# Eleven adjacency columns loaded during the edge scatters, node sums read in pieces of five blocks

## The chip, the cores and the metric

The kernel runs on one core of a Trainium2 chip. The metric is device time of one execution in microseconds (us); smaller is better. Five engines work side by side and meet only at semaphores: TensorE (PE, matrix products into the PSUM banks), VectorE (DVE), ScalarE (ACT), GpSimd (POOL) and SyncE (SP, which here only waits and issues transfers). Transfers (DMA) run on 16 engines that all queues share.

## The reference

There are 3125 nodes with 48 features and 103125 edges. A graph smoothing of two layers, a layer norm, a gated message pass over the same edges, and two more layer norms are computed, in float32:

```
deg = segment_sum(ones, r);  dinv = where(deg > 0, rsqrt(deg), 0);  w = dinv[r] * dinv[c]
for _ in range(2):
    x = segment_sum(w[:, None] * x[c], r)
x = layernorm(x0 + x)
gate = silu(edge_attr @ W1.T + b1) @ W2.T + b2 + adapt(emb, src, dst)
msg = gate * x[dst] * (cutoff(distance) * mult[dst])[:, None]
agg = segment_sum(msg, src) / clip(segment_sum(mult[dst], src), 1e-8)
out = layernorm(x + layernorm(x + agg) * gamma + beta)
```

## The kernel before

The nodes are cut into 25 blocks (`NB`) of 125 (`L`). Edges come in 810 chunks of 128 lanes; five chunks are a batch, three batches a turn, so there are 54 turns (`TURNS`).

**The scatter stage** (about 1127 us, L307 and `sort_step`) takes one batch after the other: DVE finds each edge's place among the edges with the same pair of blocks, PE makes its gate, and POOL scatters the records to DRAM (L660, five indirect transfers per batch). Six turns behind the scatters (`LAG`) runs a **shadow**: the keys of groups already scattered are read back (`load_keys`, L505, once a turn, into `kspan`), DVE turns two groups per batch into one-hot tiles (`make_hots`, L1295), PE multiplies them into adjacency counts and transposes them (`shadow`, L918 and L926), ACT copies all to SBUF (L734, L738, L742), and SP stores them in DRAM: the counts in `adj_dram` (L511), the one-hots in `ones_dram` (L515), both in `store_made`. ACT writes into three SBUF buffers in turn (`RING`), so the shadow of a batch waits in L732 until the store of the batch three before it has landed.

There are 325 groups, hence 163 shadow batches (0 to 162). When the last scatters have been ordered, batches 143 to 162 are still to be shadowed; 144 to 162 are the list `TAIL`.

**The tail and pass one.** A column of the adjacency (13 groups, 832 KB, read by `load_col` at L537 from `adj_dram`) is multiplied on PE with the node values `y3` (three bfloat16 parts) by `column` (L958 and L960, 52 matmuls), which adds into the sums of all 25 blocks in banks 0 to 4. Eleven columns (`COLS`) fit in the arena at once. SP works through its steps m of the tail: at m = 3 it loads columns 0 to 10, and at each m from 6 on it first stores batch 139 + m, then loads column 5 + m, for which it waits until PE has finished m − 5 columns. What follows in SP's program waits behind that. PE interleaves one column with each shadow from its own step 4 on (batch 147), 16 in all, and then does the other 9.

**Between the passes** DVE reads the sums of all 25 blocks (`read_sums`, L1356 and L1357), looks in two places whether overflow slots are in use (`over_slots`, `over_done`; with this data none are), scales (L1390) and splits the result into `y3` (`split_y`, L1343 to L1346). PE then clears the same five banks (L944) and runs **pass two**, columns 24 to 0, of which SP loads 14 again.

**After pass two** DVE reads the sums, makes the layer norm (`layer_norm`, L1411 to L1420) and builds the table `t3` of 25 × 81 values in three bfloat16 parts (L1429 to L1431, `split` at L1327 to L1330). The **message stage** (L1007 on, 163 steps) gathers from that table and fills the rest of the span.

## Time and profile before

| what | value |
|---|---|
| time, three runs | 1814.83 us median (1812.93 to 1816.22) |
| the profiled execution | 1812.0 us, span 1810.3 us |
| PE busy | 1380.6 us (76%) |
| DVE busy | 1498.4 us (83%) |
| ACT busy | 1127.5 us (62%) |
| POOL busy | 1141.6 us (63%) |
| DMA | 352.47 MB, mean 195 GB/s |
| granted TensorE clock, mean | 0.891 |

The span is what the profiler recorded from the first to the last instruction; the execution's own time is 1.7 us longer. Busy shares are means over stages with different limits, so the stages have to be read one by one. The granted clock is 1.00 at 2.4 GHz and 0.50 at 1.2 GHz, the two levels between which it goes.

### The profile page before, as it was taken

Reading aid. Unit: us, or ns where it says so; the run is one execution under the profiler, and the core shown is the slowest. Engines: PE = TensorE matmul, PEld = TensorE weight load, DVE = VectorE, ACT = ScalarE, POOL = GpSimd, SP = SyncE. Lnnn points to the kernel's source line nnn. Section 1 sums busy time; section 2 is a strip of 40 time slices with the busy share of each in tenths; the row PEclk is TensorE's granted clock in tenths of the full one; section 3 lists DMA queues with packets and bytes.
Section 4 is the critical chain, followed back from the end, with each engine's and each line's share of the span. In section 5 each row is a group of like instructions: output and inputs, shape, how many; then the busy total and the mean of one; then the engine's idle time right before and its main releaser. Section 6 shows DMA issues by size and latency. Waiting matters only on the chain. (4 is left out here: it accounts for less than half of the span.)

```text
span 1810.3 us, 63984 instructions
## 1 busy us (share of the span) xinstructions
PE 1380.6 (76%) x21084; PEld 1154.3 (64%) x21084; DVE 1498.4 (83%) x6467; ACT 1127.5 (62%) x2282; POOL 1141.6 (63%) x1191
## 2 busy tenths in 40 slices
PE   4886878788787777887887877477738888888880
PEld 4654656666566666665666666477737887887870
DVE  9787999999999999999999999321158888888895
ACT  0232888787778877777878787463006666666660
POOL 7277777777777777777777777700006666666660
PEclk9999898888989888889888888699979999999995
DMA  6598455555655555555555555894746888888851
GB/s 243 192 323 280 145 167 175 170 168 158 176 165 166 171 175 160 163 176 168 163 161 176 165 168 172 304 308 156 266 122 201 245 239 247 244 242 244 243 170 13
DMA packets 276000, 352.47 MB, mean 195 GB/s; under 512 B 46072, under 2 KB 242826, under 8 KB 275844
## 3 DMA queue, kind: packets, MB, share of 16 engines
q1 hardware_dynamic: 241524, 294.33, 53.8%
q10 hardware_dynamic: 7200, 33.95, 5.0%
q0 software_dynamic: 27120, 22.03, 4.1%
q8 instruction: 108, 1.77, 0.4%
q14 instruction: 48, 0.39, 0.1%
HBM read 208.79 MB, written 141.34 MB: 193 GB/s over the span
## 5 line engine op out<-in xcount | busy, mean ns | idle before, releaser
L660 POOL DMA_INDIRECT records<-rec_r,pos_r x810 | 813.2, 1004 | 289.8 <-issue 229.9
L742 ACT ACTIVATE edges_or_nodes<-banks 128x1024 fp8e4<-128x1024 bf16 x325 | 315.0, 1023 | 12.8 <-PE banks L926 12.4
L918 PE MATMUL banks<-keys_or_work 128*128 128x128 bf16 x1300 | 181.1, 297 | 185.9 <-DVE keys_or_work L1295 164.6
L1007 PE MATMUL banks<-arena 125*128 125x81 bf16 x3900 | 260.2, 200 | 76.6 <-DVE banks L1449 45.7
L918 PEld LDWEIGHTS banks<-keys_or_work 128*128 128x128 bf16 x1300 | 135.2, 120 | 283.9 <-DVE keys_or_work L1295 256.7
L1295 DVE TENSOR_TENSOR keys_or_work<-iota_g,kcur 128x1024 bf16<-128x1024 bf16 x325 | 213.2, 697 | 79.5 <-ACT edges_or_nodes L734 28.2
L1217 DVE SCALAR_TENSOR_TENSOR same<-brow_r,room_r,earlier 128x128 bf16<-128x128 f16 x810 | 275.0, 339 | 0.0
L1007 PEld LDWEIGHTS banks<-arena 125*128 125x128 fp8e4 x3900 | 203.9, 96 | 105.8 <-DVE banks L1449 74.7
L675 POOL TENSOR_TENSOR room_or_got<-room_or_got 128x256 f32<-128x256 f32 (+1 forms) x163 | 118.5, 727 | 240.4 <-ACT room_or_got L793 240.4
L1010 PE MATMUL banks<-arena 125*128 125x32 bf16 x3900 | 251.1, 178 | 0.0
L766 ACT ACTIVATE rec_r<-banks,rec_r 128x48 f32<-128x48 f32 x810 | 172.5, 305 | 120.6 <-PE banks L899 120.0
L734 ACT ACTIVATE edges_or_nodes<-keys_or_work 128x1024 fp8e4<-128x1024 bf16 (+1 forms) x163 | 187.0, 1147 | 93.3 <-DVE keys_or_work L1295 56.4
L926 PE MATMUL banks<-ident,keys_or_work 128*128 128x128 bf16 x2600 | 222.7, 253 | 7.1 <-ACT edges_or_nodes L742 7.1
L926 PEld LDWEIGHTS banks<-ident,keys_or_work 128*128 128x128 bf16 x2600 | 207.3, 125 | 11.3 <-ACT edges_or_nodes L742 10.8
L1010 PEld LDWEIGHTS banks<-arena 125*128 125x128 fp8e4 x3900 | 209.2, 97 | 0.0
L1213 DVE TENSOR_SCALAR slane_r<-iota_l,rec_r 128x128 bf16<-128x128 bf16 x810 | 206.7, 255 | 0.0
L681 POOL TENSOR_TENSOR arena<-room_or_got,arena 128x392 bf16<-128x392 f32 (+1 forms) x163 | 146.9, 902 | 82.7 <-ACT arena L806 70.9
L793 ACT ACTIVATE room_or_got<-banks 128x512 f32<-128x512 f32 (+1 forms) x163 | 97.1, 596 | 126.8 <-PE banks L1010 126.8
L899 PE MATMUL banks<-w2b_sb,hid_r 113*128 113x96 f32 x972 | 175.4, 326 | 0.2 <-ACT hid_r L754 0.2
L876 PE MATMUL banks<-attr_r,w1t_sb 104*112 104x384 f32 x324 | 162.4, 589 | 15.4 <-DMA srow_r<-sblk_dram 15.4
L899 PEld LDWEIGHTS banks<-w2b_sb,hid_r 113*128 113x128 f32 x972 | 145.7, 225 | 6.6 <-ACT hid_r L754 0.3
L886 PEld LDWEIGHTS banks<-seen_r,srct_r 25*128 25x128 bf16 x1620 | 61.3, 101 | 97.5 <-DVE seen_r L1246 89.5
(202 smaller groups left out, 2742.3 us busy)
## 6 DMA issues: line engine op xcount, KB each, us to landing
arena<-ones_dram SPq DMA_DIRECT2D x325, 192.0 KB, 2.9
ones_dram<-edges_or_nodes SPq DMA_DIRECT2D x162, 384.0 KB
records<-blank ACTq DMA_DIRECT2D x50, 663.0 KB, 7.3
arena<-records SPq DMA_DIRECT2D x325, 102.0 KB, 3.1
arena<-adj_dram SPq DMA_DIRECT2D x39, 832.0 KB, 7.2
brow_r<-bucket_dram SPq DMA_DIRECT2D x162, 160.0 KB
edges_or_nodes<-records SPq DMA_DIRECT2D x54, 465.0 KB
adj_dram<-keys_or_work SPq DMA_DIRECT2D x162, 128.0 KB
```

What stands on the lines that cost most here:

```text
L660: pool.indirect_dma_start(reach, bass.IndirectOffsetOnAxis(ap=pos_r[:, r, c:c + 1], axis=0), rec_r[:, r, c, :], None).then_inc(stored[r], 16)
L734: nc.scalar.activation(wide_s[:, k, 0:of, 0:GROUP * LANES].rearrange("p u (s l) -> p u s l", s=GROUP), hot[:, 2 * k:2 * k + of, 0, :, :].r ...
L742: nc.scalar.activation(wide_s[:, k, p, GROUP * LANES:], turned_ps(p), ACT.Copy, saturate=False).then_inc(S["turn_copied"], 1)
L766: nc.scalar.activation(rec_r[:, r, c, 0:FEAT], gate_ps[:, c % HALF, c // HALF, :], ACT.Copy, scale=rec_r[:, r, c, FEAT:FEAT + 1]).then_inc ...
L899: last = nc.tensor.matmul(gate_ps[:, j, :, :], hid_r[:, k, j * LANES:(j + 1) * LANES], w2b_sb[:, :], start=True, stop=True, skip_group_che ...
L918: last = nc.tensor.matmul(counts_ps[:, PAIR_G * p + t // 2, :], hot[:, 2 * k + p, 1, :, t // 2 + t % 2 * 2], hot[:, 2 * k + p, 0, :, t // ...
L926: last = nc.tensor.transpose(turned[:, a, t, :], hot[:, 2 * k + p, a, :, t], ident[:, :])
L1007: nc.tensor.matmul(got_ps(m)[:, i, t, 0:TW], hot_t[0:L, u, 1, t, :], t3[:, p, j * TW:(j + 1) * TW], start=(p == 0), stop=(p == 2), skip_gr ...
L1010: last = nc.tensor.matmul(got_ps(m)[:, i, t, TW:GW], hot_t[0:L, u, 0, t, :], s3[:, p, b * EMB:(b + 1) * EMB], start=(p == 0), stop=(p == 2 ...
L1213: ins = V.tensor_scalar(slane_r[:, k, c, :], iota_l[:, :], rec_r[:, r, c, FEAT + 1:FEAT + 2], None, ALU.is_equal)
L1217: V.scalar_tensor_tensor(same[:, c, :], brow_r[:, k, c * LANES:(c + 1) * LANES], room_r[:, k, c, 0:1], earlier[:, :], ALU.is_equal, ALU.mu ...
L1295: V.tensor_tensor(hot[:, g, :, :, :], iota_g[:, :, :].rearrange("p (o l) s -> p o l s", o=1).to_broadcast([LANES, 2, LANES, GROUP]), keys. ...
```

## The change

- **Loads during the scatters.** In turns 10 to 33 SP issues, behind the third batch of each turn, one transfer of six groups (`feed_and_fill`, 128 × 1536 bfloat16, 384 KB) from `adj_dram` into the place where columns 0 to 10 will be read. The one-hot blocks `blocks_r` move behind that place in the arena. The eleven loads at m = 3 and their wait for the last scatter are gone, as is the rest of what their place had to wait for.
- **Order in the tail.** PE's first column comes after its step 2 (batch 145) instead of step 4, so 18 are interleaved and 7 follow. SP's loads of columns 11 to 23 begin at m = 5 instead of 6. DVE makes the one-hots of batch 144 before the degree arithmetic and those of batch 145 before the root comes back; the others still follow `split_y`.
- **Pieces between the passes.** Pass two adds into banks 5, 6, 7, 3 and 4. ACT reads the low sums of five blocks at a time (`low_put`), DVE adds the high sums (`read_piece`) and scales and splits these five blocks (`split_piece`), in the order of pass two; PE clears banks 5 to 7 at once, 3 and 4 when two pieces have been read, and starts on a piece's columns when it is there. The overflow check is one instead of two on DVE.
- **After pass two** ACT reads the low sums of 15 and then 10 blocks, DVE adds the high ones. The 33 values per node of `t3` that don't depend on the sums are made during pass two; `t3` lies where the records' keys were, no longer in the arena.

```diff
+PRE_FIRST, PRE_TURNS = HEAD + 2, 24
...
+            def feed_and_fill(it, k, odd, times):
+                feed(it, k, odd, times)
+                if k == RING - 1:
+                    for r in range(RING):
+                        hold(adj_stored[r], 16 * (it - LAG - 3))
+                    sp.dma_start(pre_r[:, bass.ds((it - PRE_FIRST) * pre_w, pre_w)],
+                                 adj_dram[:, bass.ds((it - PRE_FIRST) * pre_w, pre_w)]).then_inc(S["pre_in"], 16)
...
-                if m == 3:
-
-                    sp.wait_ge(S["deg_done"], TURNS * RING)
-                    sp.wait_ge(S["pos_made"], TURNS * RING)
-                    for j in range(COLS):
-                        load_col(j, j, 0)
-                if 6 <= m < 6 + NB - 1 - COLS:
-                    j = COLS + m - 6
+                if 5 <= m < 5 + NB - 1 - COLS:
+                    j = COLS + m - 5
                     load_col(j, j % COLS, j - COLS + 1)
...
+                act.wait_ge(S["col_done"], NB * (layer + 1))
+                over_slots(act, layer, copy_over, over_added)
+                for first, at, of in (LAST_SUMS if layer else [(SUMS[0][g], 5 * g, 1) for g in PIECES]):
+                    if layer:
+                        act.wait_ge(S["parts_made"], 6)
+                    nc.scalar.activation(y_low[:, at:at + 5 * of, :].rearrange("p (k r) f -> p k r f", k=of), sums_in(first, of)[1], ACT.Copy).then_inc(S["low_put"], 1)
...
-                if m == 4:
+                if m == 2:
                     pe.wait_ge(S["parts_made"], 1)
                     pe.wait_ge(S["gate_put"], BATCH * RING * TURNS)
                     clear_sums(range(5))
-                if m >= 4:
+                if m >= 2:
                     column(0, done)
...
-                    pe.wait_ge(S["parts_made"], 2)
-                    clear_sums(range(5))
+                    pe.wait_ge(S["adj_copied"], BATCHES)
+                    pe.wait_ge(S["turn_copied"], ALL)
+                    clear_sums((5, 6, 7))
+                    pe.wait_ge(S["piece_read"], 2)
+                    clear_sums((3, 4))
                     for i in range(NB):
+                        if i % 5 == 0:
+                            pe.wait_ge(S["parts_made"], 2 + i // 5)
                         column(1, i)
...
+            def read_piece(g):
+
+                hi, low = sums_in(SUMS[0][g], 1)
+                mine = t_a[:, 5 * g:5 * g + 5, :]
+                dve.wait_ge(S["low_put"], PIECES.index(g) + 1)
+                V.tensor_tensor(mine.rearrange("p (k r) f -> p k r f", k=1), hi, y_low[:, 5 * g:5 * g + 5, :].rearrange("p (k r) f -> p k r f", k=1), ALU.add).then_inc(S["piece_read"], 1)
+
+            def split_piece(g):
+
+                mine, scale = t_a[:, 5 * g:5 * g + 5, :], n1[:, 2, 5 * g:5 * g + 5]
+                low, parts = y_low[:, 5 * g:5 * g + 5, :], [y3b[:, 5 * g:5 * g + 5, i, :] for i in range(3)]
+                dve.wait_ge(S["piece_read"], PIECES.index(g) + 1)
+                link(V.tensor_tensor(mine, mine, scale.rearrange("p (b a) -> p b a", a=1).to_broadcast([L, 5, FEAT]), ALU.mult))
+                link(V.tensor_copy(parts[0], mine))
+                link(V.tensor_tensor(low, mine, parts[0], ALU.subtract))
+                link(V.tensor_copy(parts[1], low))
+                V.tensor_tensor(parts[2], low, parts[1], ALU.subtract).then_inc(S["parts_made"], 1)
...
-            wide = t_b[:, :].rearrange("p (b w) -> p b w", w=TW)
-            link(V.tensor_tensor(wide[:, :, 0:FEAT], h_sb[:, :, :], nb(mult_sb[:, :]), ALU.mult))
-            link(V.tensor_copy(wide[:, :, FEAT:FEAT + 1], mult_sb[:, :].rearrange("p (b a) -> p b a", a=1)))
-            link(V.tensor_copy(wide[:, :, FEAT + 1:TW], nemb[:, :, EMB:2 * EMB]))
-            split(t3, TW, t_b[:, :], t_c[:, :])
-            dve.wait_ge(S["parts_made"], 3)
+            link(V.tensor_tensor(tb3, h_sb[:, :, :], nb(mult_sb[:, :]), ALU.mult))
+            link(V.tensor_copy(t3b[:, 0, :, 0:FEAT], tb3))
+            link(V.tensor_tensor(tc3, tb3, t3b[:, 0, :, 0:FEAT], ALU.subtract))
+            link(V.tensor_copy(t3b[:, 1, :, 0:FEAT], tc3))
+            V.tensor_tensor(t3b[:, 2, :, 0:FEAT], tc3, t3b[:, 1, :, 0:FEAT], ALU.subtract).then_inc(S["parts_made"], 1)
+            dve.wait_ge(S["parts_made"], 7)
```

How the instructions stand on three engines shows in their order. Lines of the changed kernel have other numbers: 511, 515, 505 and 537 are there 530, 534, 524 and 570.

On SP, in the first steps of the tail (m = 2 to 4), the kernel before has:

```order
L511 DMA adj_dram<-keys_or_work 128x512 [waits adj_copied]
L515 DMA ones_dram<-edges_or_nodes 128x1536 [waits hot_copied,turn_copied]
L505 DMA edges_or_nodes<-records 128x6x155 [waits stored4,stored3,stored5,stored2,kcur_made,stored1,stored0]
L511 DMA adj_dram<-keys_or_work 128x512 [waits adj_copied]
L515 DMA ones_dram<-edges_or_nodes 128x1536 [waits hot_copied,turn_copied]
L537 DMA arena<-adj_dram 128x3328 [waits adj_stored1,adj_stored0,adj_stored2,pos_made,deg_done]
L537 DMA arena<-adj_dram 128x3328 [waits adj_stored2,adj_stored1,adj_stored0] x10
L511 DMA adj_dram<-keys_or_work 128x512 [waits adj_copied]
L515 DMA ones_dram<-edges_or_nodes 128x1536 [waits hot_copied,turn_copied]
```

In the changed kernel the same place, through m = 5 and the keys of the next turn, reads:

```order
L524 DMA edges_or_nodes<-records 128x6x155 [waits stored4,stored3,stored5,stored2,kcur_made,stored1,stored0]
L530 DMA adj_dram<-keys_or_work 128x512 [waits adj_copied]
L534 DMA ones_dram<-edges_or_nodes 128x1536 [waits hot_copied,turn_copied]
L530 DMA adj_dram<-keys_or_work 128x512 [waits adj_copied]
L534 DMA ones_dram<-edges_or_nodes 128x1536 [waits hot_copied,turn_copied]
L530 DMA adj_dram<-keys_or_work 128x512 [waits adj_copied]
L534 DMA ones_dram<-edges_or_nodes 128x1536 [waits hot_copied,turn_copied]
L570 DMA arena<-adj_dram 128x3328 [waits adj_stored2,col_done,adj_stored1,adj_stored0]
L524 DMA edges_or_nodes<-records 128x6x155 [waits stored4,stored3,stored5,stored2,kcur_made,stored1,stored0]
```

The eleven column loads behind the store of m = 3 are gone, and the first load that waits for `col_done` stands one step (two stores) earlier.

On DVE, behind the last step of the scatter stage, the kernel before has:

```order
L1270 TENSOR_TENSOR pos_r<-calc 128x5 [waits dstep]
L1332 TENSOR_SCALAR n<-banks 125x25 [waits nodes_in,deg_done,pos_made]
L1333 TENSOR_SCALAR n<-banks 125x25 [waits step]
L1335 RECIPROCAL n<-n 125x25 [waits root_done]
L1336 TENSOR_TENSOR dinv<-n 125x25 [waits step]
L1348 TENSOR_TENSOR t_a<-x_sb,dinv 125x1200 [waits step]
L1343 CAST room_or_got<-t_a 125x25x48 [waits step]
```

The changed kernel has there:

```order
L1326 TENSOR_TENSOR pos_r<-calc 128x5 [waits dstep]
L1337 CAST kcur<-edges_or_nodes 128x24 [waits hot_made,kspan_in0,pos_made]
L1337 CAST kcur<-edges_or_nodes 128x24
L1351 TENSOR_TENSOR keys_or_work<-iota_g,kcur 128x1024 [waits turn_done,hot_copied,adj_done,kcur_made]
L1351 TENSOR_TENSOR keys_or_work<-iota_g,kcur 128x1024
L1382 TENSOR_SCALAR n<-banks 125x25 [waits nodes_in,deg_done]
L1383 TENSOR_SCALAR n<-banks 125x25 [waits step]
L1351 TENSOR_TENSOR keys_or_work<-iota_g,kcur 128x1024 [waits hot_copied,turn_done,adj_done]
L1351 TENSOR_TENSOR keys_or_work<-iota_g,kcur 128x1024
L1387 RECIPROCAL n<-n 125x25 [waits root_done]
```

Four one-hot tiles and the key copies now stand ahead of the scaling and splitting that PE's first column waits for.

On DVE, behind pass one, the changed kernel has, where L1356 to L1346 stood (the branch for overflow slots lies ahead of these rows and isn't taken):

```order
L1440 TENSOR_TENSOR t_a<-banks,room_or_got 125x240 [waits low_put] x2
L1447 TENSOR_TENSOR t_a<-t_a,n 125x240 [waits piece_read]
L1448 CAST room_or_got<-t_a 125x5x48 [waits step]
L1449 TENSOR_TENSOR room_or_got<-t_a,room_or_got 125x240 [waits step]
L1450 CAST room_or_got<-room_or_got 125x5x48 [waits step]
L1451 TENSOR_TENSOR room_or_got<-room_or_got 125x5x48 [waits step]
```

Seven instructions on 240 elements now stand between the end of pass one and the first part that PE can use, where there were seven on 1200.

## Rows read from the trace of the kernel before

**Rows 1.** Windows by stage: length, busy us (x instructions) per engine, PEclk, DMA, GB/s.

```profile
200.00:1127.00 927.00, 734.21 (x7832) 582.33 (x7830) 869.26 (x4708) 740.00 (x1533) 708.28 (x706) 0.86 0.57 169
1127.00:1165.80 38.80, 13.23 (x121) 11.97 (x122) 18.82 (x40) 18.05 (x26) 30.86 (x27) 0.59 0.87 315
1165.80:1242.20 76.40, 63.43 (x1133) 58.07 (x1132) 17.25 (x33) 50.18 (x60) 11.11 (x9) 0.91 0.84 276
1242.20:1260.20 18.00, 17.90 (x526) 17.77 (x523) 0.06 (x1) 1.37 (x3) 0.00 (x0) 1.00 0.25 88
1260.20:1274.50 14.30, 2.33 (x9) 0.94 (x10) 12.24 (x11) 0.00 (x0) 0.00 (x0) 0.67 0.00 0
1274.50:1325.20 50.70, 45.33 (x1300) 44.56 (x1298) 1.85 (x3) 0.00 (x0) 0.00 (x0) 0.99 0.63 239
1325.20:1350.70 25.50, 0.00 (x0) 0.00 (x1) 22.50 (x19) 0.22 (x1) 0.00 (x0) 0.59 0.70 214
```

**Rows 2.** Timeline of SP's queue in the tail.

```profile
1129.96 5.63 SPq L537 DMA_DIRECT2D arena<-adj_dram  x11
...
1146.40 10.52 SPq L511 DMA_DIRECT2D adj_dram<-keys_or_work  x1
...
1170.64 0.34 SPq L537 DMA_DIRECT2D arena<-adj_dram  x1
...
1189.80 0.39 SPq L515 DMA_DIRECT2D ones_dram<-edges_or_nodes  x1
```

**Rows 3.** Timelines of DVE, ACT and PE in the tail.

```profile
1136.95 1.41 DVE L1346 TENSOR_TENSOR room_or_got<-room_or_got 125x1200 bf16<-125x1200 f32 x1
...
1138.58 3.75 DVE L1295 TENSOR_TENSOR keys_or_work<-iota_g,kcur 128x1024 bf16<-128x1024 bf16 x6
...
1199.19 1.10 ACT L734 ACTIVATE edges_or_nodes<-keys_or_work 128x1024 fp8e4<-128x1024 bf16 x1 [2.99 <-issue]
...
1241.40 0.63 PE L918 MATMUL banks<-keys_or_work 128*128 128x128 bf16 x4
```

**Rows 4.** Section 6 of the page: transfers, KB each, median us to landing.

```profile
arena<-adj_dram SPq DMA_DIRECT2D x39, 832.0 KB, 7.2
...
edges_or_nodes<-records SPq DMA_DIRECT2D x54, 465.0 KB
adj_dram<-keys_or_work SPq DMA_DIRECT2D x162, 128.0 KB
...
ones_dram<-edges_or_nodes SPq DMA_DIRECT2D x162, 384.0 KB
```

**Rows 5.** Windows with full DMA engines, in the scatter stage and in the tail.

```profile
120.00:140.00 20.00, 15.98 (x104) 10.11 (x103) 17.60 (x108) 6.92 (x27) 15.42 (x16) 1.00 1.01 331
...
1180.00:1190.00 10.00, 7.26 (x149) 6.48 (x148) 2.21 (x7) 6.24 (x8) 0.00 (x0) 1.00 1.02 331
```

**Rows 6.** Waits in 300 to 1100 us: us in total, times, longest.

```profile
SPq L496 <- DVE same L1217: 303.0, 117, 3.9
...
POOL records L660 <- DVE pos_r L1270: 17.3, 47, 1.1
```

**Rows 7.** Groups of POOL in 120 to 140 and 400 to 600 us: busy, mean ns.

```profile
L660 POOL DMA_INDIRECT records<-rec_r,pos_r x16 | 15.7, 980 | 4.9 <-issue 4.9
...
L660 POOL DMA_INDIRECT records<-rec_r,pos_r x154 | 154.4, 1003 | 46.9 <-issue 43.0 <-DVE pos_r L1270 4.0
```

**Rows 8.** Timeline of DVE between the passes.

```profile
1264.73 0.18 DVE L1389 TENSOR_TENSOR n<-dinv 125x25 f32<-125x25 f32 x1 [1.75 <-issue]
...
1266.39 1.40 DVE L1343 CAST room_or_got<-t_a 125x1200 bf16<-125x1200 f32 x1
```

**Rows 9.** ACT's copy of 512 elements from PSUM, groups in 1170 to 1241 us.

```profile
L738 ACT ACTIVATE keys_or_work<-banks 128x512 bf16<-128x512 f32 x14 | 8.2, 582 | 3.1 <-PE banks L918 3.1
```

**Rows 10.** Timeline of DVE after pass two.

```profile
1330.15 1.41 DVE L1422 TENSOR_TENSOR t_a<-keys_or_work,dinv 125x1200 f32<-125x1200 f32 x1 [2.05 <-issue]
...
1342.93 0.59 DVE L1431 COPY keys_or_work<-nemb 125x800 f32<-125x800 f32 x1
```

More of the change, by code:

```diff
@@ L270, in carve @@
             return view if dt == F32 else view.bitcast(dt)
+        used[0] = PRE_TURNS * TURN_G * PAIR_G * LANES // 2
         blocks_r = carve(LANES, 2 * RING * 2 * BATCH * NB // 2, BF16).rearrange("p (u a c b) -> p u a c b", u=2 * RING, a=2, c=BATCH)
+        pre_w = TURN_G * PAIR_G * LANES
+        pre_r = both[:, 0:PRE_TURNS * pre_w]
         used[0] = 0
@@ L342, in build, with turn_pairs @@
         block = ctx.enter_context(nc.Block())
+        def turn_pairs(engine, body, first, last):
+            with engine.Fori(0, (last - first) // 2) as i:
+                for half in range(2):
+                    for k in range(RING):
+                        body(i * 2 + first + half, k, half, i + first // 2)
         def turns(engine, body):
@@ L349, in turns @@
                     body(it, k, it % 2, it // 2)
-            with engine.Fori(0, (TURNS - HEAD) // 2) as i:
-                for half in range(2):
-                    for k in range(RING):
-                        body(i * 2 + HEAD + half, k, half, i + HEAD // 2)
+            turn_pairs(engine, body, HEAD, TURNS)
         def batch_before(it, k, odd, times):
@@ L527, in feed @@
                     store_made(*of)
-            turns(sp, feed)
+            def feed_and_fill(it, k, odd, times):
[5 more added lines that the diff above has]
+                                 adj_dram[:, bass.ds((it - PRE_FIRST) * pre_w, pre_w)]).then_inc(S["pre_in"], 16)
+            for it in range(HEAD):
+                for k in range(RING):
+                    feed(it, k, it % 2, it // 2)
+            turn_pairs(sp, feed, HEAD, PRE_FIRST)
+            turn_pairs(sp, feed_and_fill, PRE_FIRST, PRE_FIRST + PRE_TURNS)
+            turn_pairs(sp, feed, PRE_FIRST + PRE_TURNS, TURNS)
             def load_col(j, slot, use):
@@ L1316, in _ @@
             sort_step(TURNS, 0, TURNS % 2, TURNS // 2, front=False)
+            for it, k in TAIL[:1]:
+                make_hots(it, k, it % 2, it // 2)
             dve.wait_ge(S["deg_done"], TURNS * RING)
@@ L1420, in layer_norm @@
                 link(V.tensor_tensor(v3, v3, nb(n1[:, 3, :]), ALU.mult))
-            link(V.tensor_tensor(t_a[:, :, :], acc[:, :, 0:FEAT], nb(dinv[:, :]), ALU.mult))
-            all_landed(dve, wide_stored)
+            for i, (first, at, of) in enumerate(LAST_SUMS):
+                dve.wait_ge(S["low_put"], 6 + i)
+                link(V.tensor_tensor(t_a[:, at:at + 5 * of, :].rearrange("p (k r) f -> p k r f", k=of), sums_in(first, of)[0],
+                                     y_low[:, at:at + 5 * of, :].rearrange("p (k r) f -> p k r f", k=of), ALU.add))
+            link(V.tensor_tensor(t_a[:, :, :], t_a[:, :, :], nb(dinv[:, :]), ALU.mult))
             link(V.tensor_tensor(h_sb[:, :, :], t_a[:, :, :], x_sb[:, :, :], ALU.add))
```

142 lines of the change are left out of this document (83 added, 59 removed).

## The prediction

> **What bounds the kernel now.** I read the windows by stage first [rows 1]. The scatter stage (927 of the 1810.3 us from 200 us on) has DVE busy 94% with the DMA engines at 0.57. The waits there say the same: DVE waits for no other engine, POOL waits for DVE's `pos_r` 47 times, and SP spends 303.0 us waiting for DVE's ranking [rows 6]. So 6.5 us a batch is DVE's pace, with POOL close behind: its indirect transfers cost 1003 ns each plus 0.30 us of fixed issue, 5 × 1.31 = 6.5 us too [rows 7] (the same 0.30 stands there 154 times, 46.9 us). The edit touches neither engine's program there.
>
> What it touches are the next six windows, 223.4 us long. From 1127 to 1165.8 PE is busy 13.2 of 38.8 us. SP issues eleven column loads at 1129.96, and the next thing one sees is a store whose issue alone takes 10.52 us at 1146.40 [rows 2]: 11 × 832 KB = 9.37 MB [rows 4] go ahead of every store of the tail, at 315 GB/s in the mean [rows 1]. That is 30 us in which ACT can't get a buffer back.
>
> From 1170.64 us (column 0 done: the L537 issued there is the one that waits for it) to 1241.40 (last shadow on PE) 14 steps of a shadow and a column take 5.05 us each [rows 2, 3]. Two things agree in that pace. One is a chain: the store of batch 150, behind a column load, is issued at 1189.80, and ACT starts batch 153, which needs that buffer, at 1199.19 after 2.99 us of waiting [rows 2, 3]. SP's store is itself held until PE has done a column, so the chain goes round in three steps: about 1 us on SP, 7 to 9 us to landing, 4 us on ACT, 3 us on PE, 15 us. The other is the bytes: column 832 + stores 128 + 384 + a third of the keys' 465 KB make 1499 KB, 1.535 MB [rows 4], and at the 331 GB/s of a window with full engines [rows 5] that is 4.64 us. PE itself needs less: busy 63.4 us in the window [rows 1], less 4.8 us for clears and column 0 (1165.8 to 1170.6), over 14 steps, is 4.2 us.
>
> **Term 1, the tail and pass one.** DVE gets four one-hot tiles ahead of its split, at six in 3.75 us 2.5 us, and the keys' two small copies, some 0.3 us. The split's last operation, which starts at 1136.95 and ends at 1138.4 [rows 3], moves about 3.0 us later, to 1141.4. PE has shadowed batches 144 and 145 by then, at ACT's pace of 50.2 us for 15 batches, 3.3 us [rows 1]. Clears and column 0 took 4.8 us before (1165.8 to 1170.6); the same again gives column 0 at 1146.2 where it was at 1170.6: 24.4 us earlier, with 17 instead of 15 steps still to come.
>
> The step pace afterwards is the term that I can only bound. At its step m SP now waits for m − 4 columns, the last of which PE does after the shadow of batch 140 + m; it was 141 + m. So the store of batch 140 + m, which stands behind, is held one step less, and the chain of 15 us goes round in four steps, 3.8 us. It no longer binds. PE's own 4.2 us is the lower bound (4.0 as estimate for a clock of 1.00 instead of 0.91, half of it the column: 18.0 / 9 = 2.0 us [rows 1]); the bytes' 4.64 us are the upper one, but for the 13 steps that carry a column load only, and with one step of slack at either end. I take 4.4 us over all 17 steps, between the two: 1146.2 + 74.8 = 1221.0, plus 7 columns × 2.0 = 14.0, is 1235.0. Before it was 1260.2. **Term 1: −25.2 us**; by 4.0 us a step −32, by 5.05 −14.
>
> The Trainium skill (DMA: Bandwidth & Descriptors, section Bandwidth) gives about 358 GB/s as what HBM allows a core. By it the step's bytes would take 4.29 us, 0.35 us less than by the row; no window of this mix reached it, and the row decides.
>
> **Term 2, between the passes.** Now 14.3 us: 4.5 us to L1389, of which 1.75 is idle for two overflow checks and the rest two reads of all sums, then 0.2, five operations like L1343 at 1.40 and a few hundredths between them, 7.2 us, and PE's clears for the rest, 2.3 us [rows 1, 8]. After it: DVE's small product and one check (0.9 us, half of the 1.75; the whole 1.75 as upper bound), beside which ACT does its check and then a copy of 240 elements, 0.38 us. No row has that form, but 512 elements take 0.58 [rows 9], so it lies between 0.27 (in proportion) and 0.58. Then DVE adds a piece and the next, 0.31 us each, and splits in five operations: 1.40 us is 1200 elements [rows 8], so 240 are 0.28 plus about 0.05 us, 1.6 us in all. Sum 0.1 + 0.9 + 0.4 + 0.6 + 1.6 = 3.6, with semaphores 4.0 us. PE's clears of banks 5 to 7 lie beside this, those of 3 and 4 (0.9 us) start when the second piece is read and end before the first part is there. **Term 2: −10.3 us** (−8.5 by the upper values). The four other pieces cost 1.9 us each, and PE has 5 × 2.0 us of columns before it wants the next: hidden. If that cover were gone it would be 7.6 us.
>
> **Term 3, after pass two.** Before, 5.0 us from the last column to L1422 [rows 1, 10]. After: check 0.9, ACT's 720 elements 0.8 by rows 9 (DVE waits), DVE's 720 and 480 by L1343's rate 0.9 and 0.6: 3.3 us, −1.7. The table: from a small copy of 0.2 us ahead of L1431 to the end it was 1350.7 − 1342.7 = 8.0 us [rows 1, 10]; four operations on 1200 elements remain. The casts write 48 of every 81 places; the same form at L1343 took 1.40 us [rows 8], four times 1.43 is 5.7, −2.3. If the two casts ran as L1431 does (800 elements in 0.59 [rows 10], 0.9 for 1200), it would be −3.3. **Term 3: −3.9 us** (−2.5 to −5). What moves into pass two is 5 us of small work on DVE, which idles there for 48.8 of 50.7 us [rows 1].
>
> L1431 and L1343 differ by a factor of 1.6 per element though both have one source in SBUF. The Trainium skill (VectorE: DVE Perf Modes, What auto-detection actually checks) asks that the outermost dimensions of source and destination be both even or equal, which a 25 × 32 to 25 × 32 copy meets and a cast of 1200 in one run to 25 × 48 doesn't: by that rule the table's casts stay at 1.40 us, and the rows above agree.
>
> **Term 4, the scatter stage.** Added are 24 transfers of 393 KB, 1.2 us of full engines in a turn of 19.6, six per cent more on 0.57. SP has the time to issue them (it waits 303 of 800 us [rows 6]) and their waits are for stores two turns old. The keys behind them are wanted a turn later. POOL is the one with no slack, but at 331 GB/s its transfer took 980 ns, not more than the 1003 at 169 GB/s [rows 1, 5, 7]. **Term 4: 0**, up to +5 (0.2 us a turn).
>
> **Pass two** keeps its 25 columns and 14 loads: 50.7 us, ±2, perhaps 1 us less as its first matmuls no longer follow a gap at clock 0.67 [rows 1].
>
> **Sum.** −25.2 − 10.3 − 3.9 = −39.4 us. The profiled execution's own time is 1812.0 (span 1810.3 and 1.7 around it), so 1772.6; the median of three lies 2.8 above that execution, so **1775 us**.
>
> **The rivals.**
> - *The pace stays.* If the 5.05 us a step are the DMA queues' and not the chain's (the bytes per step are unchanged, and 276 GB/s at a share of 0.84 [rows 1] is not far from full), then 1146 + 17 × 5.05 + 14 = 1246 and the total is −28: 1787 us. For it: the stores stand behind the column's bytes in any order. Against: a window at 331 leaves 8%.
> - *PE's pace.* If the slack of four buffers takes up the bytes and only PE counts, 4.0 us a step: 1228, −46 in all, 1769 us.
> - *Pass two starves.* The pieces come too late or PE waits at a piece, term 2 shrinks to 0: 1785 us. Nothing in the rows makes a piece cost 10 us.
> - *The early loads slow the scatters.* Each one's 1.2 us is exposed on DVE or POOL: +28 us, 1803. From 1.65 us a turn on (24 × 1.65 = 39.6) the change is slower than before; that needs more than the transfer's own length, so it would have to be POOL's scatters falling back behind them so far that DVE waits for `stored`; at 2 us a turn it is +48, 1823 us. Rows 7 speak against it.
> - *The early loads come late or don't relieve the stores:* PE's first column waits for `pre_in`. The last of them is issued at turn 33 of 54, some 400 us ahead; I give it nothing.
>
> **How the numbers follow.** Forecast (1771 to 1782) 0.50; PE's pace 0.15; the pace stays 0.21; pass two starves 0.05; scatters slowed but still a gain 0.06; slowed into a loss 0.03. Faster than 1811.2 (0.2%, about what a measurement of this kernel tells from no change) is all but the last: 0.95; same 0.02; slower 0.03. The range for 8 in 10 takes in the forecast and both other paces, 1765 to 1790.
>
> **What would show it.** Column 0 near 1146 and no store issue of 10 us: right on the tail's start. A step pace of 4.2 to 4.6 with the DMA share above 0.9 there; at 5 the first rival. A gap of 4 to 5 us between the last L960 and the first one of pass two, with `low_put` released 1.4 us after it. Casts of 1.4 us into `t3`. A turn of 19.6 us with and without an early load. Wrong it would be if the granted clock, 0.91 there [rows 1], fell in the denser tail: at the lower level (0.5) all the way PE's 4.2 us could double.

## The result and the profile after

The changed kernel takes 1764.01 us (median of four runs, 1763.22 to 1764.90), the kernel before beside it 1813.95 us (1812.93 to 1816.22): a ratio of 0.9723, with an interval of 0.9706 to 0.974. That is 49.9 us less where 39.4 had been forecast, and 1 us below the low end of the range. The profiled execution took 1763.91 us, with a span of 1762.2 us; against the span of 1810.3 us before that is 48.1 us less, and the ledger below goes by these two.

The stages of the changed kernel by windows, which answer to [rows 1] (columns as there). The stretches are, in order: from the last scatter's ranking to the first column, the steps with a column load, the last shadows, the last eight columns, the gap between the passes, pass two, and the stretch up to the first gather:

```profile
1128.40:1142.40 14.00, 8.43 (x112) 6.89 (x110) 13.66 (x23) 11.32 (x14) 11.25 (x10) 0.70 0.27 93
1142.40:1193.70 51.30, 45.76 (x919) 43.01 (x917) 17.71 (x34) 39.49 (x47) 29.32 (x24) 1.00 1.02 358
1193.70:1208.50 14.80, 14.19 (x302) 13.68 (x301) 2.25 (x6) 14.16 (x17) 0.00 (x0) 1.00 0.77 284
1208.50:1223.70 15.20, 15.14 (x428) 14.72 (x425) 0.00 (x0) 2.21 (x4) 0.00 (x0) 1.00 0.29 103
1223.70:1228.10 4.40, 1.41 (x5) 0.34 (x5) 2.79 (x9) 1.42 (x5) 0.00 (x0) 1.00 0.01 2
1228.10:1280.30 52.20, 47.82 (x1300) 47.34 (x1300) 17.91 (x35) 0.00 (x0) 0.00 (x0) 0.93 0.62 232
1280.30:1302.00 21.70, 0.15 (x5) 0.04 (x2) 19.13 (x18) 1.46 (x3) 0.00 (x0) 0.58 0.81 251
```

Three things are to be seen. The second row is the tail: PE is busy 89% at a granted clock of 1.00, and the DMA share is 1.02 at 358 GB/s, where before the clock was 0.91 and the DMA engines stood at 0.84 and 276 GB/s. The gap is 4.4 us where it was 14.3. And pass two takes 52.2 us, in 47.8 of which PE is busy.

SP's timeline in the tail, which answers to [rows 2] (start, duration, queue, line, transfer); L570 is the column load, L530 and L534 are the two stores that stand behind it:

```profile
1142.42 0.34 SPq L570 DMA_DIRECT2D arena<-adj_dram  x1
...
1143.44 1.45 SPq L530 DMA_DIRECT2D adj_dram<-keys_or_work  x1
1144.99 0.43 SPq L534 DMA_DIRECT2D ones_dram<-edges_or_nodes  x1
1146.02 0.34 SPq L570 DMA_DIRECT2D arena<-adj_dram  x1
1146.42 0.63 SPq L530 DMA_DIRECT2D adj_dram<-keys_or_work  x1
1147.14 0.89 SPq L534 DMA_DIRECT2D ones_dram<-edges_or_nodes  x1
1149.63 0.35 SPq L570 DMA_DIRECT2D arena<-adj_dram  x1
...
1193.71 0.35 SPq L570 DMA_DIRECT2D arena<-adj_dram  x1
```

The first L570 is the one that waits for column 0: done at 1142.4 us, before at 1170.64. The last row is the thirteenth load; between the thirteen lie twelve intervals of 4.27 us in the mean. No store is late behind a burst: the longest issue among the stores up to 1165 us took 1.53 us, where one took 10.52 us before.

Forty us out of the tail in windows of 10 us:

```profile
1153.00:1163.00 10.00, 8.22 (x162) 7.53 (x159) 2.05 (x4) 7.64 (x10) 8.16 (x7) 1.00 1.06 356
1163.00:1173.00 10.00, 7.96 (x157) 7.26 (x155) 4.39 (x8) 7.12 (x10) 7.90 (x7) 1.00 1.04 384
1173.00:1183.00 10.00, 8.49 (x162) 7.50 (x160) 2.85 (x6) 7.61 (x9) 4.79 (x4) 1.00 1.06 358
1183.00:1193.00 10.00, 9.79 (x219) 9.47 (x217) 3.43 (x7) 8.69 (x11) 0.00 (x0) 1.00 1.04 402
```

The mean of the four is 375 GB/s. The 331 GB/s of [rows 5], from which the prediction took the price of a byte, was no ceiling. The kernel before shows that as well, in a place that the prediction did not use, the column loads of its pass two:

```profile
1285.00:1295.00 10.00, 8.33 (x246) 8.21 (x243) 0.00 (x0) 0.00 (x0) 0.00 (x0) 1.00 1.01 402
```

DVE's and ACT's timeline between the passes (the idle time before an instruction and what ended it stand in brackets), which answers to [rows 8]:

```profile
1224.95 1.42 ACT L820 ACTIVATE room_or_got<-banks 125x240 f32<-125x240 f32 x5 [14.24 <-issue]
```

```profile
1223.73 0.18 DVE L1432 TENSOR_TENSOR n<-dinv 125x25 f32<-125x25 f32 x1 [22.14 <-PE banks L998]
1225.35 0.72 DVE L1440 TENSOR_TENSOR t_a<-banks,room_or_got 125x240 f32<-125x240 f32 x2 [1.44 <-ACT room_or_got L820]
1225.99 0.40 DVE L1447 TENSOR_TENSOR t_a<-t_a,n 125x240 f32<-125x240 f32 x1
1226.42 0.40 DVE L1448 CAST room_or_got<-t_a 125x240 bf16<-125x240 f32 x1
```

ACT's first piece starts 1.2 us after the last column. An operation on 240 elements takes 0.40 to 0.41 us.

DVE after pass two, which answers to [rows 10]:

```profile
1281.98 1.60 DVE L1499 TENSOR_TENSOR t_a<-banks,room_or_got 125x720 f32<-125x720 f32 x2 [34.97 <-ACT room_or_got L820]
1283.62 1.41 DVE L1501 TENSOR_TENSOR t_a<-t_a,dinv 125x1200 f32<-125x1200 f32 x1
...
1296.17 1.40 DVE L1507 CAST edges_or_nodes<-keys_or_work 125x1200 bf16<-125x1200 f32 x1
1297.61 1.41 DVE L1508 TENSOR_TENSOR keys_or_work<-keys_or_work,edges_or_nodes 125x1200 f32<-125x1200 f32 x1
1299.06 1.41 DVE L1509 CAST edges_or_nodes<-keys_or_work 125x1200 bf16<-125x1200 f32 x1
```

The stretch takes 21.7 us where it took 25.5.

**The ledger, by the two spans.** Scatter loop −1.4 us (last `pos_r` at 1128.28 instead of 1129.72), tail and pass one −35.0 (from there to the end of pass one: 95.4 us instead of 130.4), gap −9.9, pass two +1.5, after pass two −3.8, message stage +0.6: −48.0.

### The profile page after: what moved, and what is told of

Same layout as the page of the kernel before. It is cut to its first block and busy times, and to the rows that moved or that the text cites. A ratio compares the mean times of both kernels' runs of the same rounds, so it can differ in the third digit from the quotient of the medians.

```text
span 1762.2 us, 64042 instructions
## 1 busy us (share of the span) xinstructions
PE 1371.5 (78%) x21084; PEld 1149.0 (65%) x21084; DVE 1500.9 (85%) x6494; ACT 1130.0 (64%) x2289; POOL 1143.1 (65%) x1191
## 5 line engine op out<-in xcount | busy, mean ns | idle before, releaser
L687 POOL DMA_INDIRECT records<-rec_r,pos_r x810 | 814.7, 1006 | 287.6 <-issue 230.5
L769 ACT ACTIVATE edges_or_nodes<-banks 128x1024 fp8e4<-128x1024 bf16 x325 | 315.1, 1023 | 13.6 <-PE banks L961 13.3
L1056 PE MATMUL banks<-edges_or_nodes,arena 125*128 125x81 bf16 x3900 | 261.3, 201 | 72.3 <-DVE banks L1527 46.1
L1056 PEld LDWEIGHTS banks<-edges_or_nodes,arena 125*128 125x128 fp8e4 x3900 | 204.5, 96 | 101.5 <-DVE banks L1527 74.5
L761 ACT ACTIVATE edges_or_nodes<-keys_or_work 128x1024 fp8e4<-128x1024 bf16 (+1 forms) x163 | 187.4, 1150 | 61.7 <-DVE keys_or_work L1351 49.3
L1059 PEld LDWEIGHTS banks<-arena 125*128 125x128 fp8e4 x3900 | 210.0, 97 | 0.0
```

The source lines that it names most:

```text
L687: pool.indirect_dma_start(reach, bass.IndirectOffsetOnAxis(ap=pos_r[:, r, c:c + 1], axis=0), rec_r[:, r, c, :], None).then_inc(stored[r], 16)
L761: nc.scalar.activation(wide_s[:, k, 0:of, 0:GROUP * LANES].rearrange("p u (s l) -> p u s l", s=GROUP), hot[:, 2 * k:2 * k + of, 0, :, :].r ...
L769: nc.scalar.activation(wide_s[:, k, p, GROUP * LANES:], turned_ps(p), ACT.Copy, saturate=False).then_inc(S["turn_copied"], 1)
L1056: nc.tensor.matmul(got_ps(m)[:, i, t, 0:TW], hot_t[0:L, u, 1, t, :], t3[:, p, j * TW:(j + 1) * TW], start=(p == 0), stop=(p == 2), skip_gr ...
L1059: last = nc.tensor.matmul(got_ps(m)[:, i, t, TW:GW], hot_t[0:L, u, 0, t, :], s3[:, p, b * EMB:(b + 1) * EMB], start=(p == 0), stop=(p == 2 ...
```

## The experiments

Eleven kernels ran. The kernel before ran beside each; its median was 1815.67 us for the first four, 1812.90 for the next four and 1811.55 for the last three, so ratios to it are what compares across them. Next to the ratio I give the **tail length** of the profiled execution: from DVE's last `pos_r` to DVE's first instruction after pass one. It leaves out the end of the scatter loop, which lay anywhere between 1122.5 and 1132.8 us in these thirteen profiles, with and without early loads. The loop's −1.4 us therefore shows no effect.

| kernel | median us | ratio to before | tail length us |
|---|---|---|---|
| before | 1813.95 | 1 | 130.4 |
| changed | 1764.01 | 0.9723 (0.9706 to 0.974) | 95.4 |
| e1: loads a step earlier | 1782.47 | 0.981 (0.9776 to 0.9844) | 114.1 |
| e2: loads a step later | 1763.65 | 0.970 (0.9672 to 0.9728) | 93.5 |
| e3: first columns in the tail | 1780.88 | 0.979 (0.9752 to 0.9828) | 110.1 |
| e4: tail in the order of before | 1791.78 | 0.9862 (0.9834 to 0.989) | 122.1 |
| e5: half the bytes | 1753.80 | 0.9665 (0.9649 to 0.9681) | 89.9 |
| e6: no third part | 1760.91 | 0.9713 (0.9693 to 0.9734) | 90.5 |
| e7: both | 1748.92 | 0.9635 (0.9617 to 0.9653) | 81.8 |
| e9: pieces alone | 1797.57 | 0.9908 (0.9883 to 0.9933) | 130.3 |
| e10: before, loads a step later | 1793.45 | 0.9901 (0.9871 to 0.993) | 116.1 |
| e11: as e4, loads a step later | 1768.79 | 0.9751 (0.9719 to 0.9783) | 102.9 |
| e8: early loads four times | 1763.18 | 0.9717 (0.9687 to 0.9747) | 99.9 |

The theories at the start: **chain** (a store held behind a column load, its landing, ACT's copy, PE's shadow and column, and with that the load three steps on; three steps for one way round before, four after), **bytes** (the 1.535 MB of a step), and **PE** (its own work per step).

### e1, the loads one step earlier

```diff
-                if 5 <= m < 5 + NB - 1 - COLS:
-                    j = COLS + m - 5
+                if 4 <= m < 4 + NB - 1 - COLS:
+                    j = COLS + m - 4
```

> The changed kernel with SP's thirteen loads of the tail one step earlier: the bytes and PE's work are the same, but a load, and the store queued behind it, is again held until PE has done the column of one step later, as in the kernel before. Theory 'chain' (the buffer's way round: held store, landing, ACT, PE, 15 us, was what made the step 5.05 us, and it went from three steps to four): the step goes from 4.12 back to about 5.0 us over 14 to 16 steps, 13 to 15 us more, 1777 to 1779 us. Theory 'bytes' (the step was and is as long as its 1.535 MB take) and theory 'PE' (PE's 3.6 to 3.8 us of work a step and what it waits for ACT): the step stays at 4.1 us and the time within 2 us of the changed kernel's 1764.

Measured: 0.981 instead of 0.9723, which is some 16 us more, and a tail 18.7 us longer. The mean interval between column loads is 5.72 us (1143.17 to 1211.85 us, twelve intervals) where it is 4.27 in the changed kernel. SP's timeline shows the chain:

```profile
1143.17 0.34 SPq L570 DMA_DIRECT2D arena<-adj_dram  x1
...
1146.77 0.35 SPq L570 DMA_DIRECT2D arena<-adj_dram  x1
...
1150.38 0.34 SPq L570 DMA_DIRECT2D arena<-adj_dram  x1
1150.78 0.53 SPq L530 DMA_DIRECT2D adj_dram<-keys_or_work  x1
1151.41 0.44 SPq L534 DMA_DIRECT2D ones_dram<-edges_or_nodes  x1
1156.84 0.35 SPq L570 DMA_DIRECT2D arena<-adj_dram  x1
...
1166.34 0.35 SPq L570 DMA_DIRECT2D arena<-adj_dram  x1
...
1169.96 0.34 SPq L570 DMA_DIRECT2D arena<-adj_dram  x1
...
1173.58 0.34 SPq L570 DMA_DIRECT2D arena<-adj_dram  x1
...
1183.69 0.35 SPq L570 DMA_DIRECT2D arena<-adj_dram  x1
```

Three loads come 3.6 us apart, which is PE's pace, and then there is a hole of about 10 us: the three buffers are gone at once and come back at once. One way round, piece by piece (the store of the one-hots, ACT's first and last copies of the batch three later, PE's transposes of the batch behind it):

```profile
1167.99 0.58 SPq L534 DMA_DIRECT2D ones_dram<-edges_or_nodes  x1
1175.82 1.10 ACT L761 ACTIVATE edges_or_nodes<-keys_or_work 128x1024 fp8e4<-128x1024 bf16 x1 [6.14 <-issue]
1177.31 1.93 ACT L769 ACTIVATE edges_or_nodes<-banks 128x1024 fp8e4<-128x1024 bf16 x2
1179.29 1.90 PE L961 MATMUL banks<-ident,keys_or_work 128*128 128x128 bf16 x16 [0.63 <-ACT edges_or_nodes L769]
```

It begins with the load issued at 1166.34, behind which the store stands. ACT has waited 6.1 us when it gets the buffer, 7.8 us after the store's issue. PE's column follows the transposes, and the load that waits for this column is the one at 1183.69, three loads on: 17.35 us, or 5.8 a step. Same bytes, same matmuls, one step less of slack. Chain is shown; bytes and PE alone are not enough for this kernel.

### e2, the loads one step later

The diff is that of e1 with 6 in place of 4.

> The changed kernel with the thirteen loads one step later: the chain goes round in five steps. If some of the four-step chain is still in the 4.12 us (ACT waits 11.4 us in all for a buffer there), the step falls toward PE's 3.7 us: up to 16 x 0.4 = 6 us less, 1758. If bytes or PE set it, no change: within 1.5 us of 1764.

Measured: 0.970 against 0.9723 with overlapping intervals, a tail 1.9 us shorter: no difference that can be told. ACT's waits for a buffer fall (6.1 us instead of 11.4 between 1142 and 1215 us), but nothing follows from it. With four steps the chain is no longer what holds the pace.

### e3, the first columns loaded in the tail

```diff
-            turn_pairs(sp, feed_and_fill, PRE_FIRST, PRE_FIRST + PRE_TURNS)
-            turn_pairs(sp, feed, PRE_FIRST + PRE_TURNS, TURNS)
+            turn_pairs(sp, feed, PRE_FIRST, TURNS)
...
+                if m == 3:
+                    for i in range(PRE_TURNS):
...
+                        sp.dma_start(pre_r[:, i * pre_w:(i + 1) * pre_w],
+                                     adj_dram[:, i * pre_w:(i + 1) * pre_w]).then_inc(S["pre_in"], 16)
```

> The changed kernel with its 24 early loads issued in the tail in one go (at SP's step 3, where the kernel before had its eleven column loads), the loop as before, all else as changed. Theory 'burst' (9.4 MB ahead of the tail's stores held ACT and PE back): at 358 GB/s they take 26 us, column 0 is done at about 1142 + 18 = 1160 instead of 1142.4, part of the delay is made up by shadows that still run on free buffers; total 12 to 20 us more than 1764. Rival 'order' (the earlier first column came from the order of one-hot tiles, split and shadows, and not from where the bytes went): within 3 us of 1764. It also shows what the early loads cost in the scatter loop: if the loop ends at 1128.3 here as in the changed kernel, nothing.

Measured: 0.979, about 12 us more than the changed kernel; the tail is 14.7 us longer. Its waits between 1128 and 1165 us (engine, line, what was waited for: sum, times, longest):

```profile
DVE keys_or_work L1356 <- PE banks L966: 15.8, 1, 15.8
ACT edges_or_nodes L766 <- DMA ones_dram<-edges_or_nodes: 14.9, 1, 14.9
PEld banks L1001 <- DMA arena<-adj_dram: 13.8, 1, 13.8
```

One store lands late behind the burst and ACT waits 14.9 us for its buffer; PE waits 13.8 us for its first column. Burst is shown. With the rest of the change in place, moving these bytes into the loop is worth about 12 us, less than a quarter of the whole.

### e4 and e11, the order of the tail as before

e4 puts DVE's one-hots of batches 144 and 145 back behind `split_y`, PE's first column back to its step 4 and SP's loads back to m = 6. e11 is e4 with the loads from m = 7.

```diff
-            for it, k in TAIL[2:]:
+            for it, k in TAIL:
                 make_hots(it, k, it % 2, it // 2)
...
-                if m == 2:
+                if m == 4:
...
-                if m >= 2:
+                if m >= 4:
...
-                if 5 <= m < 5 + NB - 1 - COLS:
-                    j = COLS + m - 5
+                if 6 <= m < 6 + NB - 1 - COLS:
+                    j = COLS + m - 6
```

> The changed kernel with the order of the tail as before on DVE (split before all the one-hot tiles), on PE (first column at its fifth shadow) and on SP (loads from its step 6), the early loads and the pieces kept. Theory 'chain': the three-step chain is back, column 0 is done near 1150 and 14 steps of 5.05 us follow, then 10 columns of 1.8: pass one ends at 1238.6 instead of 1223.7, about 15 us more, 1779. Theories 'bytes' and 'PE': 1150 + 14 x 4.12 + 18 = 1225.6, 2 us more, 1766.

> The changed kernel with the order of the tail as before on DVE and PE (split ahead of all one-hot tiles, first column at the fifth shadow) but with SP's loads from its step 7, so that the chain goes round in four steps. With the loads from step 6 it was 28 us over the changed kernel. Theory 'two terms' (late first column 10 us, chain the rest): about 10 to 14 us over the changed kernel, 1775. Rival 'all of the 28 is the late start': about 1790 again.

Measured: e4 0.9862 and a tail of 122.1 us, 26.7 longer than that of the changed kernel. The 15 us that I had expected were too few (by the ratios it is 25): column 0 was done at 1154.9 instead of near 1150, and the way round was 16.5 us (5.49 us a step, 1154.88 to 1220.80 us in twelve intervals), not 15. e11, one number away from it, is at 0.9751 with a tail of 102.9 us: 19.2 of the 26.7 us are the chain, 7.5 the late first column (25.0 us after the last `pos_r` instead of 14.1). By the ratios they are 20 and 5 us, and the 5 lie within the noise. "Two terms" holds, in other shares than expected, and "all is the late start" falls.

### e10, the kernel before with its loads one step later

```diff
-                if 6 <= m < 6 + NB - 1 - COLS:
-                    j = COLS + m - 6
+                if 7 <= m < 7 + NB - 1 - COLS:
+                    j = COLS + m - 7
```

> The kernel before with its thirteen loads of the tail one step later and nothing else: a held store waits one column less, so that the chain goes round in four steps instead of three. Theory 'chain' (three steps for a way round of 15 to 17 us were the bound of the 5.05 us a step, with 276 GB/s of bytes not yet full): 14 steps fall from 5.05 to the bytes' 4.2 us, 12 us less than before, 1802. Rival 'bytes even there' (the burst's backlog and full queues set the pace): within 2 us of before.

Measured: 0.9901, 18 us less than before, and a tail 14.3 us shorter, with no other line touched; 12 had been expected. After its burst the loads come every 4.02 us (1163.05 to 1211.30 us, twelve intervals). Chain is what bound the kernel before.

### e5, e6 and e7, what binds the changed tail

```diff
+                part_of = PAIRS * LANES // of
-                sp.dma_start(col_r[:, slot, :, :].rearrange("p q l -> p (q l)"),
-                             adj_dram[:, j * PAIRS * LANES:(j + 1) * PAIRS * LANES])
+                sp.dma_start(col_r[:, slot, :, :].rearrange("p q l -> p (q l)")[:, 0:part_of],
+                             adj_dram[:, j * PAIRS * LANES:j * PAIRS * LANES + part_of])
...
-                    load_col(j, j % COLS, j - COLS + 1)
+                    load_col(j, j % COLS, j - COLS + 1, 2)
...
+                    if layer == 0 and i < NB - 1:
+                        continue
                     last = nc.tensor.matmul(sums[:, FEAT:2 * FEAT], col_r[0:L, slot, q, :], ...
```

The first two parts are e5: each of the thirteen loads leaves out the second half of its column, and every matmul stays. The last is e6: the matmuls of the third part are left out in pass one, but for the last column, and every byte stays. Both together are e7.

> The changed kernel with the thirteen column loads of the tail moving only the first half of each column (416 instead of 832 KB; the other half of these slots keeps the counts of an older column, so the sums of pass one are not the reference's; left out is only the transfer, every matmul is done). Theory 'bytes' (1.535 MB a step at 358 GB/s, 4.29 us, is what holds the step at 4.12): the step falls to PE's and ACT's own 3.5 to 3.7 us, 16 x 0.5 = 7 to 9 us less, 1756. Theory 'PE' (PE's work a step and its waits for ACT's copy of the same shadow): the step stays, within 2 us of 1764.

> The changed kernel without the matmuls of the third part in pass one (the lowest part of the values is left out of the sums, but for the last column's): a column takes PE about 0.6 us less of its 1.79. Theory 'PE': the step falls by it, 16 x 0.55 + 8 x 0.6 = 13 us less, 1751. Theory 'bytes': only the eight columns after the last shadow become shorter, 5 us less, 1759.

> The changed kernel with half the bytes of the thirteen loads and without pass one's third part (both of the above left out). Theory 'PE': as without the third part alone, 1751. Theory 'bytes' with PE close behind: the step falls to ACT's 3.3 us, 16 x 0.8 + 5 = 18 us less, 1746.

Measured, against the changed kernel, by the ratios and by the tail of the one profile each:

| kernel | by the ratios | by the tail |
|---|---|---|
| e5: half the bytes | −10.5 us | −5.5 us |
| e6: no third part | −1.8 us, within the noise | −4.9 us |
| e7: both | −16.0 us | −13.6 us |

The sizes are thus known to a few us only. Of e6's 4.9 us, 3.2 come behind the last shadow, which is half a one (12.3 us instead of 15.5); the steps before it are hardly shorter (from SP's first load in the tail to that shadow 64.8 us, in the changed kernel 65.9). So bytes bind the steps with a load, with PE right behind. Windows of 1150 to 1190 us, e5 first, then e6:

```profile
1150.00:1190.00 40.00, 37.70 (x780) 36.50 (x778) 15.36 (x30) 35.77 (x42) 25.59 (x21) 1.00 1.02 329
```

```profile
1150.00:1190.00 40.00, 29.89 (x441) 26.94 (x439) 12.69 (x25) 31.07 (x36) 23.82 (x19) 0.91 1.05 372
```

With half the bytes PE is busy 94% of the time. Without the third part PE idles a quarter of it, while the DMA engines go on at a share of 1.05 and 372 GB/s. The 13 us that I had given to "PE" were refuted by e6, and the 18 us for "bytes with PE close behind" were 13.6 to 16 in e7, where ACT, busy 36.45 of the same 40 us, was the busiest engine.

### e8, the early loads four times

```diff
+                    for u in range(3):
+                        sp.dma_start(spare_dram[u, :, bass.ds((it - PRE_FIRST) * pre_w, pre_w)],
+                                     adj_dram[:, bass.ds((it - PRE_FIRST) * pre_w, pre_w)]).then_inc(S["pre_in"], 16)
```

> The changed kernel in which each of the 24 early loads is followed by three copies of the same 393 KB from DRAM to unused DRAM (28 MB more read and written during the scatter loop, nothing of the computation left out). Theory 'idle queues' (DMA engines busy 0.62 there, DVE sets the pace): the share rises to 0.8 or more and the loop's end moves by less than 3 us; 1764 to 1768. Rival 'contention' (POOL's scatters of 1006 ns and DVE's 6.5 us a batch run near the same pace, any lengthening of a transfer shows): POOL's transfer lengthens by 0.1 us or more, 5 x 72 x 0.1 = 36 us more, 1800.

Measured: 0.9717, the same as the changed kernel, and the loop ended at 1126.1 us, no later than elsewhere. The tail of its one profile is 4.4 us longer than the changed kernel's, though the whole takes as long. The window of 300 to 900 us in e8, and POOL's scatters in it (calls, busy us and mean ns, then the idle time before them), of e8 and of the changed kernel:

```profile
300.00:900.00 600.00, 476.10 (x5074) 377.93 (x5071) 562.11 (x3052) 472.24 (x1000) 460.64 (x458) 0.86 0.74 225
```

```profile
L691 POOL DMA_INDIRECT records<-rec_r,pos_r x458 | 460.9, 1006 | 139.6 <-issue 128.7 <-DVE pos_r L1330 11.0
```

```profile
L687 POOL DMA_INDIRECT records<-rec_r,pos_r x459 | 461.7, 1006 | 139.9 <-issue 127.5 <-DVE pos_r L1326 12.2 <-ACT rec_r L793 0.3
```

With a DMA share of 0.74 instead of 0.60 a scatter still takes 1006 ns, and DVE is busy 562.11 of 600 us as before (562.12 in the changed kernel). Idle queues is shown as far as 0.74; the share of 0.8 that I had expected was not reached.

### e9, the pieces and the early table alone

The changes of e3 and e4 together, so that of the whole change only the pieces, the banks and the table are left.

> The kernel before with the pieces, the five other banks and the early table alone: first columns loaded in the tail in one go, the order of the tail as before on DVE, PE and SP. Theory 'separate terms': the gap between the passes falls by 9.9 us and the stretch after pass two by 3.8, pass two gives 1.5 back: 12 us less than before, 1802. Rival 'the gap is worth more or less where the tail is late' (PE's clock after the gap): under 8 or over 16 us.

Measured: 0.9908, 16.7 us by the ratio (interval 12 to 21) and 12.6 by the spans (1797.7 and 1810.3 us), with a tail of 130.3 us that is the one of before. By stages, pass two took 51.5 us (1265.98 to 1317.5), 0.8 more than before, and the stretch behind it 21.7, as in the changed kernel. The spans and stages agree with the 12 us of "separate terms"; the ratio alone would not exclude the rival's "over 16".

## Why the prediction was right in kind and 9 us short

**The sum.** Forecast for the profiled execution were 1772.6 us, measured 1763.9; the other 2.7 of the 11.4 us between 1775.4 (which the text rounds) and 1764.0 is the distance of the median from the profiled execution, which the changed kernel didn't have (0.1 us instead of 2.8). Of the 8.7 us, Term 1 missed 11.3; the gap (0.4), pass two (1.5), the table (0.1) and the message stage (0.6) missed the other way, with a few hundredths of rounding.

**Term 1, start of the tail: right in kind, 3.8 us short.** Column 0 was forecast for 1146.2 us and done at 1142.4. Of that 1.4 us is the scatter loop, which varies by more than that. DVE's split ended at 1139.25 us instead of 1141.4; without the loop's share that is 0.7 us. The rest, 1.6 us, is the price of clears and column, for which I took 4.8 us from [rows 1]; they took 3.1 us (1139.3 to 1142.4). Four of the five clears of the changed kernel (start, duration, idle before):

```profile
1139.31 1.04 PE L979 MATMUL banks<-none 128*128 128x512 bf16 x4 [0.85 <-DVE room_or_got L1398]
```

Before, PE had stood still for 13.9 us until shortly ahead of them, and the granted clock over clears and column (1165.8 to 1170.6) was 0.62; now it is 1.00 (1139.3 to 1142.4) at the same work.

**Term 1, the pace: the step that failed.** "I take 4.4 us over all 17 steps, between the two." It was 4.05: pass one ended at 1223.7 us, seven columns at 1.78 before it are 12.5, and 1211.2 − 1142.4 is 68.8 us for 17 steps. That is 6.0 us less than 17 × 4.4 made. It splits by the loads. The twelve intervals between the thirteen loads took 4.27 us each (51.3 us, 1142.42 to 1193.71), which is 1.5 us less than 12 × 4.4. The last five steps, without a load, took 3.5 us each (17.5 us, the last one with half a shadow), which is 4.5 us less than 5 × 4.4; PE was busy there 14.19 of 14.80 us (third row of the stages). The prediction said itself that the upper bound held for 13 steps only, and then charged 4.4 for all 17.

Both prices behind the 4.4 were too high as well. PE's 4.2 us was busy time at a granted clock of 0.91; at 1.00 PE is busy 62.59 of the 68.8 us, 3.7 us a step. The bytes' 4.64 us went by the 331 GB/s of two windows [rows 5]; the steps with a load moved 358 in the mean, 375 in the four windows above, and 1.535 MB at these rates are 4.3 and 4.1 us. The rival "PE's pace" at 4.0 us a step came nearest, and in part by luck: for the steps with a load e6 shows that less work on PE hardly shortens them, and e5 and e7 that bytes come first; its own ground holds for the last five alone.

The Trainium skill's figure of about 358 GB/s (DMA: Bandwidth & Descriptors, section Bandwidth), by which a step would take 4.29 us as an estimate, was nearer than the row that I preferred. The trace has 358 GB/s and 4.27 us in the mean of the steps with a load, but the windows of 384 and 402 GB/s are above the figure, which the same section gives as a core's share when both cores of a pair stream; one core ran here.

**Term 1, the columns behind: 1.5 us.** I divided the window's 18.0 us by 9 columns, and the row itself says 526 matmuls [rows 1], which are 10.1 columns of 52: the one interleaved behind the last shadow and the other 9. A column is 1.78 us and not 2.0.

**Term 1, the chain: right.** That the chain of three steps bound the kernel before, and that the change gives it a fourth, is shown by e1, e10 and by e4 against e11: 18.7, 14.3 and 19.2 us of tail (16, 18 and 20 us by the ratios) for one step of SP's program. It is the largest part of the change. One way to split the 35.0 us, each part with those ahead of it in place: early loads 8.3 (before to e4), the fourth step 19.2 (e4 to e11), the earlier first column 7.5 (e11 to changed). The parts depend on the order: with the chain at four steps and the first column early the loads are worth 14.7 (e3). The lengths are of single profiles, and two that should agree, those of the changed kernel and e8, differ by 4.4 us; parts of a few us are no better than that. The prediction made the pace of three steps 5.05 us, and e1 and e4 show 5.72 and 5.49 without the burst ahead of them; why theirs is longer than the one of before was not tested.

**Term 2: right, −9.9 for −10.3.** The gap is 4.4 us for 4.0. Small operations take 0.40 us where I had 0.33: 240 elements at 0.40 and 1200 at 1.41 make 1.05 ns for an element and 0.15 us that doesn't depend on them, and I had 0.05 for that. A later piece takes 2.5 us and not 1.9, and stays hidden behind 9 us of columns.

**Term 3: right, −3.8 for −3.9.** The casts of the table took 1.40 and 1.41 us, as L1343 does; `t3` is written in runs of 48 from one run of 1200. The kernel before cast the whole table from one run of 2025 elements into another, and needed less time for more elements:

```profile
1343.56 1.22 DVE L1327 CAST arena<-keys_or_work 125x2025 bf16<-125x2025 f32 x1
```

So the new form of the table costs the cast its faster rate (1.17 ns an element instead of 0.60), and the term gained by doing fewer elements behind pass two. The Trainium skill's rule on outermost dimensions (VectorE: DVE Perf Modes, What auto-detection actually checks) agrees with both rows.

**Term 4: right.** 0 for 0, with room: e8 moved four times the bytes for nothing.

**Pass two: +1.5 us, within the ±2, and the other way than hoped.** "Perhaps 1 us less as its first matmuls no longer follow a gap at clock 0.67" did not come: the low clock now falls into the pass itself. The first 5 us of pass two, before and changed:

```profile
1274.50:1279.50 5.00, 5.00 (x141) 5.00 (x140) 1.85 (x3) 0.00 (x0) 0.00 (x0) 0.92 0.36 118
```

```profile
1228.10:1233.10 5.00, 4.90 (x101) 4.90 (x102) 4.66 (x14) 0.00 (x0) 0.00 (x0) 0.66 0.24 66
```

At a clock of 0.66 instead of 0.92 it did 40 matmuls fewer, some 1.4 us at 52 in 1.78 us. In e9 the clock was 0.70 there and pass two 0.8 us longer than before, so at least that part comes with the pieces; the rest is open.

**The rivals.** "The pace stays" is out: it reckoned with the queues being full at 276 GB/s, and e10 moves the same bytes in a tail 14 us shorter. "Pass two starves" and "the early loads slow the scatters" are out. The range failed at its low end since its lowest case held everything but the pace fixed; an earlier start and the wrong column could come on top of the fast pace, and did.

## What to carry to other kernels

Where a queue in program order holds a store behind a load that waits for compute, count the steps for one way round and divide the measured time of one way round by them (17.35 us by three in e1). If that is above what bytes and engines need, moving the waiting load by a single step is worth more than any byte saved: here 14 to 19 us for one number. The throughput of a window bounds nothing as long as the window itself is part of such a chain; take the rate of a byte from the highest windows of the trace, not from one that happens to be full: pass two of the kernel before stood at 402 GB/s where I took 331. Price steps with and without a load apart. And count columns by the instructions in the row before dividing.

## What the runs showed that I had not expected

- The buffers go round in clumps. With three steps for 17 us the loads don't come every 5.7 us but twice after 3.6 and then after a hole of 6 to 10 us (e1). The mean granted clock was lower too, 0.80 between 1157 and 1217 us in e1, with 1.00 in the changed tail.
- One core drew 402 GB/s over 10 us with its DMA engines full, while windows of nearly the same share (1.02) stood at 329 with the half columns of e5 and at 331 in [rows 5]. A share near 1 doesn't tell the rate.
- In e6, PE was busy 75% and got a clock of 0.91; in the changed kernel it was busy 86% in the same 40 us and got 1.00. So part of the time that the missing matmuls would have saved went to the lower clock.
